# Scores of one unit in every slot, and a new order of the tail slots on three engines

**Profiler page.** The page is one execution under the profiler, slowest core; times in us unless marked ns, Lnnn a source line. Parts: engine busy times, 40 slices in busy tenths (PEclk is TensorE's granted clock), DMA queues, the critical chain, the costliest instruction groups (busy, mean ns, idle before and its releaser), DMA issues.

```text
span 578.5 us, 8936 instructions
## 1 busy us (share of the span) xinstructions
PE 567.7 (98%) x2782; PEld 472.9 (82%) x2782; DVE 373.0 (64%) x655; ACT 328.4 (57%) x981; POOL 285.2 (49%) x296
## 2 busy tenths in 40 slices
PE   8999999999999999999999999999999999989997
PEld 7888888878887888888888888888888888868885
DVE  3973221366786777667776876686677667877654
ACT  6245476466647655566656466656655566644421
POOL 2467697554766474446424552645274313533331
PEclk9999999999999999999999999999999999999999
DMA  8977745446544553454445445544643546232301
GB/s 288 349 222 208 261 133 213 107 149 183 151 112 127 179 143 92 144 148 147 127 130 167 117 115 150 157 113 118 188 141 83 147 112 200 74 74 56 110 36 56
DMA packets 78258, 84.28 MB, mean 146 GB/s; under 512 B 8434, under 2 KB 51442, under 8 KB 77956
## 3 DMA queue, kind: packets, MB, share of 16 engines
q1 hardware_dynamic: 78212, 83.72, 49.1%
HBM read 54.33 MB, written 29.36 MB: 145 GB/s over the span
## 4 chain that ended last, share of the span: by engine, by line
PE 69%; DVE 5%; ACT 2%; POOL 1%; issue 1%; ACTq 0%; DVEq 0%
PE out_ps L1302 27%; PE score_ps L1276 8%; PE qx_ps L1212 4%; PE qx_ps L1213 4%; PE qx_ps L1214 4%; PE qy_ps L1214 3%; PE qy_ps L1212 3%; PE qy_ps L1213 3%; PE att_ps L1212 2%; PE att_ps L1214 2%; PE att_ps L1213 2%; PE qy_ps L1375 2%; ACT prob L806 1%; PE qy_ps L1382 1%; POOL wo_lo L564 1%
## 5 line engine op out<-in xcount | busy, mean ns | idle before, releaser
L806 ACT ACTIVATE prob<-score_ps,neg_max 128x128 f32<-128x128 f32 x256 | 90.7, 366 | 139.6 <-DVE neg_max L1046 139.6
L564 POOL TENSOR_TENSOR wq_lo<-sum_q,wq_hi 128x256 fp32r<-128x256 f32 x64 | 51.1, 806 | 113.4 <-ACT wq_hi L709 113.4
L1302 PE MATMUL out_ps<-wo_hi,ot_hi 128*128 128x512 f32 x224 | 87.9, 392 | 0.2 <-DVE ot_lo L1072 0.2
L1302 PE MATMUL out_ps<-wo_hi,ot_lo 128*128 128x512 f32 x224 | 87.6, 391 | 0.0
L1302 PE MATMUL out_ps<-wo_lo,ot_hi 128*128 128x512 f32 x224 | 87.2, 389 | 0.0
L564 POOL TENSOR_TENSOR wq_lo<-raw_q,wq_hi 128x256 fp32r<-128x256 f32 x48 | 42.0, 886 | 34.9 <-ACT wq_hi L709 34.9
L982 DVE TENSOR_TENSOR pt_lo<-pt_raw,pt_hi 128x512 fp32r<-128x512 f32 x58 | 54.2, 934 | 6.5 <-ACT pt_hi L709 6.1
L1072 DVE SCALAR_TENSOR_TENSOR ot_lo<-att_ps,bias_v,ot_hi 128x512 fp32r<-128x512 f32 x64 | 46.9, 734 | 11.7 <-ACT ot_hi L819 10.4
L819 ACT ACTIVATE ot_hi<-att_ps,bias_v 128x512 fp32r<-128x512 f32 x64 | 44.9, 702 | 16.1 <-PE att_ps L1214 16.0
L1081 DVE TENSOR_TENSOR y<-out_ps,y 128x512 f32<-128x512 f32 x64 | 43.3, 676 | 16.4 <-PE out_ps L1302 16.4
L806 ACT ACTIVATION_READ_ACCUMULATOR prob<-score_ps,neg_max 128x1 f32 x256 | 51.9, 203 | 0.0
(11 more groups left out here) (202 smaller groups left out, 1349.8 us busy)
## 6 DMA issues: line engine op xcount, KB each, us to landing
pt_kept<-turned SPq DMA_DIRECT2D x256, 64.0 KB, 1.8
pt_raw<-pt_kept SPq DMA_DIRECT2D x64, 256.0 KB, 2.7
raw_q<-in_wq SPq DMA_DIRECT2D x32, 256.0 KB, 3.4
raw_o<-in_wo SPq DMA_DIRECT2D x32, 256.0 KB, 3.3
v_kept<-vst SPq DMA_DIRECT2D x16, 256.0 KB, 4.5
k_kept<-kst SPq DMA_DIRECT2D x12, 256.0 KB, 3.5
ctx_raw<-in_ctx_t SPq DMA_DIRECT2D x8, 256.0 KB, 5.5
raw_v<-in_wv SPq DMA_DIRECT2D x8, 256.0 KB, 5.4
```

Source lines behind the costliest of these rows:

```text
L564: return nc.gpsimd.tensor_tensor(dst, a, b, ALU.subtract)
L806: last = nc.scalar.activation(prob[:, h, :], score_ps[:, par, h * P:(h + 1) * P], ACT.Exp, bias=neg_max[:, par, h:h + 1], accum_out=exp_su ...
L1302: ins = nc.tensor.matmul(out_ps[:, :], s[:, par, cols], m, start=(h == 0 and i == 0), stop=(h == H - 1 and i == 2))
```

**Old kernel.**

| what | value |
|---|---|
| time, median of 3 | 581.08 us (580.97 to 582.29) |
| time of the profiled execution | 580.63 us |
| its span | 578.5 us |
| PE busy | 567.7 us (98%) |
| DVE busy | 373.0 us (64%) |
| ACT busy | 328.4 us (57%) |
| POOL busy | 285.2 us (49%) |
| granted clock, mean | 0.999 |

**Reference program.**

```python
# x, ctx: 8 x 128 x 512; 32 query heads of 128, 8 key/value heads, so 8 groups of 4 query heads
x = x + xattn(layernorm(x), ctx)
x = x + ffn(layernorm(x))

def xattn(query, kv):
    q = (query @ Wq + bq)                   # 512 -> 4096
    k, v = split(kv @ Wkv + bkv)            # 512 -> 2 x 1024
    o = softmax(q @ k.T * scale) @ v        # per batch row, group and head
    return o @ Wo + bo                      # 4096 -> 512

def ffn(x):
    y = x @ W_base.T + b_base
    z = x @ lora_A[active].T                # 4 active experts of rank 8
    alpha = softmax(log(prior + eps) + x @ router_W[active].T + router_b[active])
    return y + sum_e alpha_e * 2 * (z_e @ lora_B[active][e].T)
```

**Patch.** Scores of unit u + 3 are taken in every slot. In slot -1 VectorE makes ot_lo of unit 0 at once. In slot 56 VectorE adds the projection and takes its statistics ahead of normalising the probabilities. In slots 58 to 63 ScalarE copies the turned row and stores the turned gate product ahead of the exponentials, and TensorE projects two heads, turns row and gate product, and projects the other two; slot 57 splits the projection in the same way.

```diff
--- before.py
+++ after.py
@@ -312,7 +312,7 @@
 
         def scored_in(u):
 
-            return [v for v in (u + 3, u + 4) if unit(v)] if u % 2 else []
+            return [u + 3] if unit(u + 3) else []
 
         def pt_early(t):
 
@@ -894,6 +894,9 @@
                 if w == 0 or u == -1:
                     for o_group, h in parts[:2]:
                         high_o(o_group, h)
+                if mix is not None and u < UNITS:
+                    turn_x2(turn)
+                    store_zat(mix)
                 if unit(u + 3):
                     exps(u + 3)
                 if u == -1:
@@ -906,7 +909,7 @@
                         high_o(o_group, h)
                 if turn is not None and u >= UNITS:
                     turn_x2(turn)
-                if mix is not None:
+                if mix is not None and u >= UNITS:
                     store_zat(mix)
                 for g_, i in slot_products(u):
                     if ORDER[g_][i][1] in SUM_X:
@@ -925,7 +928,7 @@
                 if u == LAST + 1:
                     act.wait_ge(az_done, 2)
                     copy(az[:, :, :], qx_ps[:, 1, 0:C * (JR + E_ACT)].rearrange("p (c n) -> p c n", c=C)).then_inc(az_stored, 1)
-                if turn is not None and u < UNITS:
+                if turn is not None and mix is None:
                     turn_x2(turn)
                 if u == LAST - 3:
                     act.wait_ge(base_in, 16)
@@ -1157,9 +1160,14 @@
                 dve.wait_ge(bsel_hi, 3)
                 minus(b_stack[rows, :], qy_ps[rows, 1, :], b_stack[rows, :].bitcast(F32)).then_inc(bsel_stored, 1)
 
+            def first_stats(u):
+
+                dve.wait_ge(y_added, u + 1)
+                row_stats(0, 0)
+                row_aggr(0, 1, B)
+
             for u in ALL_SLOTS:
                 turn, mix = ffn_batches(u)
-                late = u % B == 0
                 if unit(u + 1) and pt_early(u + 1):
                     pt_low(u + 1)
                 if unit(u + 3):
@@ -1169,14 +1177,20 @@
                         store_qy(g, i)
                 if u == -1:
                     pt_low(1)
+                    ot_low(0)
+                if u == LAST:
+                    add_y(u)
+                    first_stats(u)
+                if mix is not None:
+                    za_low(mix)
                 if unit(u + 3):
                     normalise(u + 3)
                     turn_blocks(u + 3)
-                if unit(u) and projects_first(u):
+                if unit(u) and projects_first(u) and u < LAST:
                     add_y(u)
-                if mix is not None:
-                    za_low(mix)
-                if unit(u + 1):
+                if u == LAST:
+                    second_norm(0)
+                if unit(u + 1) and u != -1:
                     ot_low(u + 1)
                 if u == LAST - 3:
                     bias_rows()
@@ -1184,12 +1198,12 @@
                     b_low()
                 if unit(u) and not projects_first(u):
                     add_y(u)
-                if LAST <= u < UNITS:
+                if LAST < u < UNITS:
                     dve.wait_ge(y_added, u + 1)
                     row_stats(u - LAST, u - LAST)
                 if turn is not None:
                     gate_logits(turn)
-                if LAST <= u < UNITS:
+                if LAST < u < UNITS:
                     row_aggr(u - LAST, 1, B + u - LAST)
                 if mix is not None:
                     dve.wait_ge(ffn_done, mix + 1)
@@ -1287,13 +1301,13 @@
                 three(att_ps[:, :], [(v_hi[g % 2][:, b, :], v_lo[g % 2][:, b, :], pt_hi[:, :], pt_lo[:, :])]
                       ).then_inc(attended, 1)
 
-            def project(u):
+            def project(u, heads_of=range(H)):
 
                 g, b = divmod(u, B)
                 par = u % 2
                 pe.wait_ge(otlo_stored, u + 1)
                 pe.wait_ge(y_added, u) if u else pe.wait_ge(*job_freed(3))
-                for h in range(H):
+                for h in heads_of:
                     if b == 0:
                         pe.wait_ge(wo_lo_done, H * g + h + 1)
                     cols = slice(h * P, (h + 1) * P)
@@ -1413,10 +1427,12 @@
                 if unit(u + 1):
                     attend(u + 1)
                 if turn is not None and u < UNITS:
+                    project(u, (0, 1))
                     turn_x2(turn)
-                if mix is not None and u < UNITS:
-                    turn_za(mix)
-                if unit(u) and not projects_first(u):
+                    if mix is not None:
+                        turn_za(mix)
+                    project(u, (2, 3))
+                elif unit(u) and not projects_first(u):
                     project(u)
                 if turn is not None:
                     lora_in(turn)
```

**Forecast.** TensorE, busy in 98% of the span, was taken to bound the kernel. About -2.6 us of removed waits and +2.7 us given back, a little better where passes overlap, made 580.4 us, range 578.0 to 582.8.

**After the run.** Change in run time: +0.57%.

| | before | after |
|---|---|---|
| time, median | 581.03 us (580.07 to 582.91, 6 runs) | 584.23 us (583.22 to 585.89, 6 runs) |
| span of the profiled execution | 578.5 us | 581.7 us |
| its own time | 580.63 us | 583.81 us |
| PE busy | 567.7 us | 568.4 us |
| granted clock, mean | 0.999 | 0.997 |

The change makes the kernel slower: ratio 1.0057, 95% interval 1.0036 to 1.0079, or 3.2 us by the medians. TensorE does the same matmuls. Its idle time grows by 2.5 us, from 10.8 (578.5 - 567.7) to 13.3 (581.7 - 568.4), and its busy time by 0.7, so the 3.2 us are waits and a lower clock.

A forecast was written before the change was run, and what follows sets the result against it.

The forecast's parts named there:

- within 0.3%: Whole kernel: time stays within 0.3% of before, chance 0.51; faster by more 0.31, slower 0.18.
- the earlier statistics of slot 56, and half a projection (1.4 us) ahead of the turn: Tail: cover about 1.5 us of the turned rows' wait for the second normalisation, and 0.5 us behind the first turn.
- The waits that it wanted to cover: Tail: turned rows wait 1.9 us for the second normalisation, about 1.5 us coverable; 0.5 us behind the first turn.
- The gains that the prediction listed: Unit 1's wait for ot_lo, 1.1 us, and the tail's covered waits, about 1.5 and 0.5 us; gain 2 to 3 us.
- The circle: Slots 59 to 61: turn, copies, exponentials, normalisation sum to 9.6 us, exceeding TensorE's slot; about 2.7 us given back.
- evenly spread scores can bring nothing in the middle: About 150 to 450 us: TensorE runs without a gap and no matmul is removed, so no gain.

**Why the prediction was wrong.**

The prediction was 580.4 us, range 578.0 to 582.8, with within 0.3% as the likeliest case; measured were 584.23 us against 581.03 before, slower by 0.57%.

**The main cause.** The change lets VectorE normalise row 0 in slot 56 ahead of ot_lo of unit 57. The attention of unit 58 cannot start before ot_lo is read out of the shared buffer. The normalisation waited 1.97 us for GpSimd's power, which stood behind pt_lo of unit 58, which waited for a DMA. So TensorE waited 3.04 us for ot_lo, and then worked at 1.2 instead of 2.4 GHz from 511.0 to 513.5 us. From the attention of unit 57 to that of unit 59, the same TensorE work, it takes 17.04 us instead of 13.73. With the normalisation alone moved behind ot_lo the stretch takes 13.69 us and the kernel 580.29 us; with GpSimd's power alone moved ahead of pt_lo it takes 13.78 us in the traced run, and the kernel 581.60 us. These are two edits on two engines, and each breaks the same chain. The first takes the loss away in all ten of its runs (579.16 to 581.09 us). The second does so in its trace, but its ten runs go from 579.71 to 584.42 us, and the two slowest, with a mean clock of 0.992, took as long as the kernel after, so it is the less certain cure.

**The step that failed.** The prediction said that "the earlier statistics of slot 56, and half a projection (1.4 us) ahead of the turn, cover about 1.5 us" of the wait of the turned row. It put the price of having that normalisation ahead of ot_lo on VectorE, a pass of 0.55 us, at nothing. It did not follow its input to GpSimd, and did not ask what VectorE held back while it waited. In place of a gain, the runs showed a wait of 3.04 us and about 1.0 us lost at the lower clock behind it.

The waits that it wanted to cover are gone, as forecast: the first two turned rows waited 1.10 and 0.52 us before and no longer wait. (Of the 1.1 us of such waits that are left, 0.80 is a new one in slot 61, and 0.33 at the end stood there before.) But in slot 57 this bought nothing, even with the long wait removed: 13.69 against 13.73 us. The attention of unit 58 cannot start before its probabilities are there, at 508.07 us with the normalisation behind and at 508.37 before. Before the change a second unit of scores filled TensorE's time ahead of that moment; after it that unit, about 0.9 us, comes in the next slot, behind it. The gains that the prediction listed, 1.1, 1.5 and 0.5 us, add up to 3.1 us, where its sum took 2.6; this slip is small beside the missing term.

**The clock.** The prediction had no term for it. From attention 57 to 59 the kernel after takes 3.35 us more than the one with the normalisation moved behind ot_lo. Split in two: attention 57 to 58 takes 6.91 against 4.55 us, which is the wait, 2.36 us more; attention 58 to 59 takes 10.13 against 9.14, about 1.0 us more, most of it at the lower clock. The Trainium skill, page "TensorE: Matmul & The Clock Gate", section "What's actually happening", has the array at 1.2 GHz when idle or cold; the trace agrees, with a granted clock of 0.50 behind the wait.

**The circle, oversized.** That the row turned ahead of the exponentials closes a circle through ScalarE and VectorE was right, its price was not: 2.7 us were forecast. Once round took 9.32 us into slot 59 and 9.37 into slots 60 and 61, not 9.6. Against the 9.0 and 8.1 us that the prediction took for TensorE's own slot, that is 0.3, 0.4 and 1.3 us, 2.0 in all. With the old order of ScalarE and VectorE put back alone these slots take 9.21, 9.21 and 8.31 us, since the low-rank product waits for the copied row there, so only 1.3 us come back, and the last stretch, from attention 63 to the end, takes 0.33 us more. That kernel keeps the long wait and loses 0.8 us more than after between attentions 57 and 59, at the lower clock; it takes 583.76 us, 0.5 less than after. What the circle costs in the end is therefore not settled by these times.

**The start and the middle.** That the attention of unit 1 would no longer wait 1.1 us for ot_lo was right, but little of it is left one attention later: the attention of unit 2, which did not wait before, now waits 0.96 us for pt_lo, and from attention 0 to 2, with the same TensorE work, the kernel takes 12.52 us instead of 12.70. That evenly spread scores can bring nothing in the middle was wrong. From attention 2 to 54, again with the same TensorE work, the kernel after takes 353.32 us instead of 354.63, and four variants of it, edited only in slots 56 and later, take 353.31 to 353.72. Of this, 1.04 us lie between the attentions of units 8 and 10: 12.45 us before, where the attention of unit 9 waits 0.39 us for pt_lo, and 11.41 or 11.42 in the five other kernels. In these slots the change touches nothing but the scores. This gain hides part of what the tail loses.

**What to carry to other kernels.**

Before a pass is moved ahead on an in-order engine, follow each of its inputs to the engine that makes it, and look at what stands ahead in that engine's list; a pass of 0.5 us can bring a DMA's delay with it, and everything behind it pays. The Trainium skill, page "PSUM — Partial Sum Buffer", section "Engine vs sequencer instructions", says that ScalarE, VectorE and GpSimd work their queues strictly first in, first out; the trace agrees, with the power on GpSimd at 507.91 us, behind a pass that waited for a DMA, while its input was there from 504.97. Work moved later to even out the slots may have been the filler of a wait whose end is set elsewhere, as in slot 57 here; in the middle of the same kernel the even slots gained 1.3 us. So each stretch with the same work is compared by itself.

**What was not expected of the hardware.**

A single wait in a kernel that is 98% busy was dear twice: 3.04 us of idle time were followed by about 1.0 us lost at half the clock. Waits of the same length did not cost the same. With the old order of ScalarE and VectorE put back, a wait of 3.01 us, from 508.02 to 511.03, had the granted clock at 0.50 from about 509.5, well before it ended, until 516.0; after the change the clock was at 0.50 from 510.5 to 513.5. The mean clock over 500 to 515 us was 0.81 and 0.89. What made the difference is not shown. In the profiled runs the shorter waits in the same place, 0.68 us with the normalisation moved and 1.32 us with the power ahead, left the clock at 1.00.

The time from the start to the first attention ranges from 116.77 to 118.62 us over the profiles of five kernels (the one after the change and its four variants) that run the same code up to slot 55. One profile alone would mislead on differences of this size, which is why the stretches are compared from attention to attention.
